# Paged attention: one rotary projection instead of two, halves swapped on ScalarE, second batch interleaved with the row maxima

**Profile.** The page is one execution under the profiler, slowest core; times in us unless marked ns, Lnnn a source line. Parts: engine busy times, 40 slices in busy tenths (PEclk is TensorE's granted clock), DMA queues, the critical chain, the costliest instruction groups (busy, mean ns, idle before and its releaser), DMA issues. The chain is left out here.

```text
span 2687.8 us, 36609 instructions
## 1 busy us (share of the span) xinstructions
PE 2408.5 (90%) x14277; PEld 1684.7 (63%) x14277; DVE 1423.6 (53%) x2475; ACT 945.1 (35%) x1801; POOL 495.3 (18%) x422
## 2 busy tenths in 40 slices
PE   6987778789999799889999998789998899999888
PEld 4665655333337778756667667656776577777764
DVE  8996979388853511155655654641010555465543
ACT  4453657336672132243432341312111322122132
POOL 3342320220111144210100011122221311000010
PEclk8998989879999799999999999789999999999989
DMA  3003200264420166423221320312330300000000
GB/s 116 1 1 103 70 32 1 45 163 64 73 46 14 60 234 228 152 80 101 84 83 45 89 67 9 127 34 102 106 102 25 102 13 18 13 19 12 1 34 32
DMA packets 77661, 181.48 MB, mean 68 GB/s; under 512 B 16935, under 2 KB 41129, under 8 KB 71946
## 3 DMA queue, kind: packets, MB, share of 16 engines
q1 hardware_dynamic: 64596, 126.74, 16.7%
q0 software_dynamic: 10368, 50.01, 5.5%
q10 hardware_dynamic: 2542, 2.62, 0.3%
HBM read 149.51 MB, written 25.43 MB: 65 GB/s over the span
## 5 line engine op out<-in xcount | busy, mean ns | idle before, releaser
L1660 PE MATMUL L_ffn_h_ps<-L_ffn_xgT,L_ffn_w 128*128 128x512 f32 (+2 forms) x992 | 229.0, 386 | 3.4 <-DVE L_ffn_xgT L1743 1.4
L1672 PE MATMUL L_ffn_y_ps<-L_ffn_w,L_ffn_h 128*128 128x256 f32 x1008 | 222.5, 380 | 4.8 <-issue 3.9
L1718 ACT ACTIVATE L_ffn_h<-L_ffn_h_ps,L_ffn_w 128x640 f32<-128x640 f32 (+2 forms) x184 | 101.5, 552 | 344.2 <-PE L_ffn_h_ps L1660 342.5
L1672 PEld LDWEIGHTS L_ffn_y_ps<-L_ffn_w,L_ffn_h 128*128 128x128 f32 x1008 | 189.7, 190 | 33.1 <-issue 8.3
L1660 PEld LDWEIGHTS L_ffn_h_ps<-L_ffn_xgT,L_ffn_w 128*128 128x128 f32 x992 | 152.3, 190 | 79.4 <-issue 63.1
L542 DVE TENSOR_REDUCE L_attn_neg<-L_attn_Y 128x1 f32<-128x512 f32 (+3 forms) x304 | 179.8, 653 | 30.3 <-PE L_attn_Y L416 30.1
L512 ACT ACTIVATE L_attn_room<-L_attn_Y 128x1024 f32<-128x1024 f32 (+1 forms) x192 | 145.8, 812 | 61.8 <-PE L_attn_Y L466 61.4
L1752 DVE TENSOR_TENSOR L_ffn_yg<-L_ffn_y_ps,L_ffn_w 128x256 f32<-128x256 f32 x63 | 26.7, 424 | 223.5 <-PE L_ffn_y_ps L1672 223.5
L1743 DVE COPY L_ffn_xgT<-L_ffn_t_ps 128x256 f32<-128x256 f32 x63 | 24.5, 420 | 207.9 <-PE L_ffn_t_ps L1647 207.9
L416 PE MATMUL L_attn_Y<-L_attn_K,L_attn_Q 104*128 104x512 bf16 (+3 forms) x384 | 111.4, 357 | 14.0 <-DVE L_attn_neg L542 12.2
L1793 POOL DMA_INDIRECT token_outputs<-L_ffn_yg,puts x63 | 61.8, 982 | 320.6 <-DVE L_ffn_yg L1752 320.6
(11 more groups left out here) (589 smaller groups left out, 5076.3 us busy)
## 6 DMA issues: line engine op xcount, KB each, us to landing
L_ffn_w<-in_L_ffn_w SPq DMA_DIRECT2D x8, 2180.0 KB, 9.0
L_attn_bc<-decays SPq DMA_DIRECT2D x32, 512.0 KB, 6.2
L_attn_bp<-decays SPq DMA_DIRECT2D x32, 256.0 KB, 7.0
L_attn_Q<-L_attn_q_parts SPq DMA_DIRECT2D x48, 128.0 KB, 4.5
L_attn_K<-L_attn_k_parts SPq DMA_DIRECT2D x48, 128.0 KB, 6.4
L_attn_first_w<-in_L_attn_w SPq DMA_DIRECT2D x8, 640.0 KB, 4.0
L_attn_w<-in_L_attn_w SPq DMA_DIRECT2D x8, 640.0 KB, 4.0
L_attn_v_all<-zero SPq DMA_DIRECT2D x1, 4096.0 KB, 21.4
```

The costliest lines, as they stand in the source:

```text
L1660: ins = nc.tensor.matmul(h_ps[f % 2][:, lo // CW, 0:hi - lo], w1[g % NB][:, kt, f * P:(f + 1) * P], xgT[u][:, kt, lo:hi], start=kt == 0, s ...
L1672: ins = nc.tensor.matmul(y_ps[k % 2][:], h[:, f, t * P:(t + 1) * P], w2[g % NB][:, f, :], start=f == 0, stop=f == FT - 1)
L1718: nc.scalar.activation(h[:, f, 0:n], h_ps[f % 2][:].rearrange("p c n -> p (c n)")[:, 0:n], func, bias=b1[g % NB][:, f:f + 1]).then_inc(sem ...
```

**Old kernel.**

| what | value |
|---|---|
| time, median of 3 (range) | 2692.53 us (2684.27 to 2694.2) |
| profiled execution, its own time | 2689.54 us |
| profiled execution, span | 2687.8 us |
| first projection matmul of this stage starts | 489.44 us |
| first row maximum starts on VectorE, after the last addition of the rotary products | 562.75 us |
| last maximum of item 0 merged (VectorE L550) | 584.52 us |
| weights and inputs of the next stage: SyncE issues them (L371, L3068) | 574.56 to 583.34 us |
| first exponential (ScalarE L512) | 592.49 us |
| stretch 505 to 536 us: PE, DVE, ACT, POOL busy | 25.07, 13.11, 11.21, 17.37 us |
| stretch 536 to 574 us: the same, and the share of DMA busy | 30.60, 26.18, 10.30, 17.36 us, 0.92 |
| stretch 574 to 600 us: PE and DVE busy, granted clock | 23.99, 24.04 us, 0.61 |

**Reference program.**

```python
def _apply_rope(x, cos, sin):
    x1 = x[..., 0::2]
    x2 = x[..., 1::2]
    c = cos[None, :, None, :]
    s = sin[None, :, None, :]
    out = jnp.stack([x1 * c - x2 * s, x1 * s + x2 * c], axis=-1)
    return out.reshape(x.shape)
B, T, E = x.shape
H = N_HEAD
D = E // H
q = (x @ wq).reshape(B, T, H, D)
lat = x @ w_down
k = (lat @ wk_up).reshape(B, T, H, D)
v = (lat @ wv_up).reshape(B, T, H, D)
cos, sin = _rope_tables(T, D, x.dtype)
q = _apply_rope(q, cos, sin)
k = _apply_rope(k, cos, sin)
scale = 1.0 / jnp.sqrt(jnp.asarray(D, x.dtype))
scores = jnp.einsum('bqhd,bkhd->bhqk', q, k) * scale
pages = jnp.arange(T) // PAGE_SIZE
allowed = pages[None, :] <= pages[:, None]
scores = jnp.where(allowed[None, None], scores, jnp.finfo(scores.dtype).min)
attn = jax.nn.softmax(scores, axis=-1)
out = jnp.einsum('bhqk,bkhd->bqhd', attn, v).reshape(B, T, E)
return out @ wo
```

**Change tried.** Queries and keys are projected once, with the channels in such an order that the two members of a rotary pair lie 64 partitions apart. ScalarE copies the upper half of the result to the lower half of another buffer and the lower to the upper, and that buffer takes the place of the second projection. In the first batch VectorE takes the first of the two subtractions from GpSimd. PSUM is used in slots of one unit. Each unit is stored with four transfers of 32 partitions in place of two of 64; queries and keys of the same heads now come one after the other, so that items 0 and 1 are loaded after unit 1 and item 2 after unit 3. The last three products of the second batch come between the row maxima of item 0, and so do the last two rotary sums on VectorE.

```diff
-    wq = early.tiles["wq"].rearrange("p k (r d) -> p k r d", r=2)
-    wk, wv, wdown, cos, sin = [early.tiles[n] for n in ("wk", "wv", "wdown", "cos", "sin")]
+    wq, wk, wv, wdown, cos, sin = [early.tiles[n] for n in ("wq", "wk", "wv", "wdown", "cos", "sin")]
...
-                    src = parts_dram[which][part:part + 1, it:it + 1, :, :].rearrange("c i (j d) t -> (c i d) j t", d=DH)
+                    src = parts_dram[which][part:part + 1, it:it + 1, :, :].rearrange("c i (d j) t -> (c i d) j t", d=DH)
...
+        NUNIT = NR + 3
+        LAT, VS, ROTS = 0, (3, 4), (1, 2, 5, 6)
+        place_of = lambda u: u // NR * NUNIT + ROTS[u % NR]
+        PER_STORE = 16 * 4
+        UNITS_OF = lambda it: it // NG * 2 + it % NG // 2 + 1
+
+        def slot(n):
+            return Y[1][:, n % 2, :, :]
...
-            for b in range(B):
-                for r in range(NR):
-                    if b == 1 and r < SLOTS:
-                        sp.wait_ge(stored[r // 2], 16 * NR)
-                        load(sp, r)
-                    sp.wait_ge(part_done[2], b * NR + r + 1)
-                    for g in range(2):
-                        it = b * NG + r % 2 * 2 + g
-                        sp.dma_start(parts_dram[r // 2][:, it:it + 1, :, :].rearrange("c i p t -> p (c i) t"),
-                                     parts[g * G * DH:(g + 1) * G * DH, r % 2, :, :]).then_inc(stored[r % 2], 16)
+            for u in range(B * NR):
+                sp.wait_ge(part_done[2], u + 1)
+                for g in range(2):
+                    it = u // NR * NG + u % NR // 2 * 2 + g
+                    for half in range(2):
+                        sp.dma_start(parts_dram[u % 2][:, it:it + 1, half * 32:half * 32 + 32, :].rearrange("c i p t -> p (c i) t"),
+                                     parts[half * 64 + g * 32:half * 64 + g * 32 + 32, u % 2, :, :]).then_inc(stored[u % 2], 16)
+                if u in (1, 3):
+                    for par in range(2):
+                        sp.wait_ge(stored[par], PER_STORE * (u // 2 + 1))
+                    for it in ((0, 1) if u == 1 else (2,)):
+                        load(sp, it)
...
+        def query(pe, b, mt):
+            n = place_of(b * NR + 2 * mt)
+            slot_free(pe, n)
+            for c in range(2):
+                for kt in range(KT):
+                    mm = nc.tensor.matmul(slot(n)[:, c, :], wq[:, kt, mt * P:(mt + 1) * P],
+                                          xT[:, kt, bass.ds(b * T + c * CW, CW)], start=kt == 0, stop=kt == KT - 1)
+            mm.then_inc(projected, 1)
...
+            latent(pe, 0)
+            query(pe, 0, 0)
+            key(pe, 0, 0)
+            value(pe, 0, 0)
+            value(pe, 0, 1)
+            query(pe, 0, 1)
+            key(pe, 0, 1)
+            latent(pe, 1)
+            query(pe, 1, 0)
+            key(pe, 1, 0)
+            value(pe, 1, 0)
...
+        def swap_halves(act, u):
+
+            n = place_of(u)
+            act.wait_ge(projected, n + 1)
+            if u >= 2:
+                act.wait_ge(full_done, u - 1)
+            y = slot(n).rearrange("p c n -> p (c n)")
+            nc.scalar.copy(rot[0:64, u % 2, :], y[64:128, :])
+            nc.scalar.copy(rot[64:128, u % 2, :], y[0:64, :]).then_inc(swapped, 1)
+
+        def first_part(act, u):
+            act.wait_ge(full_done, u + 1)
+            if u >= 2:
+                act.wait_ge(stored[u % 2], PER_STORE * (u // 2))
+            nc.scalar.copy(parts[:, u % 2, 0, :], full[:, u % 2, :]).then_inc(part_done[0], 1)
+
+        def second_part(act, u):
+            act.wait_ge(rest_done, u + 1)
+            nc.scalar.copy(parts[:, u % 2, 1, :], rest[:, u % 2, :]).then_inc(part_done[1], 1)
...
+            latent_copy(act, 0)
+            swap_halves(act, 0)
+            swap_halves(act, 1)
+            first_part(act, 0)
+            value_copy(act, 0, 0)
+            second_part(act, 0)
+            first_part(act, 1)
+            value_copy(act, 0, 1)
+            second_part(act, 1)
+            swap_halves(act, 2)
+            swap_halves(act, 3)
+            first_part(act, 2)
+            second_part(act, 2)
+            latent_copy(act, 1)
+            first_part(act, 3)
+            swap_halves(act, 4)
+            second_part(act, 3)
+            swap_halves(act, 5)
+            first_part(act, 4)
+            value_copy(act, 1, 0)
+            second_part(act, 4)
+            first_part(act, 5)
+            second_part(act, 5)
+            value_copy(act, 1, 1)
+            for u in (6, 7):
+                swap_halves(act, u)
+                first_part(act, u)
+                second_part(act, u)
...
+        def plain(dve, u):
+            dve.wait_ge(swapped, u + 1)
+            if u >= 2:
+                dve.wait_ge(rest_done, u - 1)
+            nc.vector.tensor_tensor(full[:, u % 2, :], slot(place_of(u)).rearrange("p c n -> p (c n)"), cos,
+                                    ALU.mult).then_inc(plain_done, 1)
+
+        def rotated(dve, u):
+            nc.vector.tensor_tensor(rot[:, u % 2, :], rot[:, u % 2, :], sin, ALU.mult).then_inc(rot_done, 1)
+            dve.wait_ge(plain_done, u + 1)
+            dve.wait_ge(rot_done, u + 1)
+            nc.vector.tensor_tensor(full[:, u % 2, :], full[:, u % 2, :], rot[:, u % 2, :],
+                                    ALU.add).then_inc(full_done, 1)
+
+        def subtract_first(eng, op, u):
+            eng.wait_ge(part_done[0], u + 1)
+            if u >= 2:
+                eng.wait_ge(part_done[2], u - 1)
+            op.tensor_tensor(rest[:, u % 2, :], full[:, u % 2, :], parts[:, u % 2, 0, :], ALU.subtract).then_inc(rest_done, 1)
 
         def projections_on_vector(dve):
             dve.wait_ge(early.loaded, early.all)
-            for b in range(B):
-                for r in range(NR):
-                    n = b * NR + r
-                    y = Y[UNIT_OF[r] % 2]
-                    dve.wait_ge(projected, b * NUNIT + UNIT_OF[r] + 1)
-
-                    dve.wait_ge(part_done[2], b * NR + max(0, r - 1) if r else b * NR)
-                    nc.vector.tensor_tensor(full[:, r % 2, :], y[:, 0, :, :].rearrange("p c n -> p (c n)"), cos,
-                                            ALU.mult).then_inc(plain_done, 1)
-                    nc.vector.tensor_tensor(rot[:, r % 2, :], y[:, 1, :, :].rearrange("p c n -> p (c n)"), sin,
-                                            ALU.mult).then_inc(rot_done, 1)
-                    dve.wait_ge(plain_done, n + 1)
-                    dve.wait_ge(rot_done, n + 1)
-                    nc.vector.tensor_tensor(full[:, r % 2, :], full[:, r % 2, :], rot[:, r % 2, :],
-                                            ALU.add).then_inc(full_done, 1)
+            for u in (0, 2):
+                plain(dve, u)
+                rotated(dve, u)
+                plain(dve, u + 1)
+                subtract_first(dve, nc.vector, u)
+                rotated(dve, u + 1)
+                subtract_first(dve, nc.vector, u + 1)
+            for u in (NR, NR + 1):
+                plain(dve, u)
+                rotated(dve, u)
...
+                if u >= NR:
+                    subtract_first(pool, nc.gpsimd, u)
+                pool.wait_ge(part_done[1], u + 1)
+                nc.gpsimd.tensor_tensor(parts[:, u % 2, 2, :], rest[:, u % 2, :], parts[:, u % 2, 1, :],
+                                        ALU.subtract).then_inc(part_done[2], 1)
...
             for n in range(NU):
                 row_max(pe, 0, n)
+                if n == 7:
+                    value(pe, 1, 1)
+                if n == 15:
+                    query(pe, 1, 1)
+                if n == 25:
+                    key(pe, 1, 1)
...
             for n in range(NU):
                 maximum(0, n)
+                for u, at in ((6, 19), (7, 29)):
+                    if n == at:
+                        plain(dve, u)
+                        rotated(dve, u)
```

More of the change, by code:

```diff
@@ L145, in paged_early @@
     room = weights.enter_context(nc.sbuf_tensor("L1_attn_room", [P, 4096], F32))
-    return v_all, weights, room, Early(nc, "L1_attn", A, {"wdown": tile(KT, P), "wq": tile(KT, 2 * D), "wv": tile(D), "wk": tile(2, D),
+    return v_all, weights, room, Early(nc, "L1_attn", A, {"wdown": tile(KT, P), "wq": tile(KT, D), "wv": tile(D), "wk": tile(D),
                                                           "cos": tile(T), "sin": tile(T)}, room=room)
@@ L197, in load @@
                 for n, part in enumerate(PARTS[which]):
-                    src = parts_dram[which][part:part + 1, it:it + 1, :, :].rearrange("c i (j d) t -> (c i d) j t", d=DH)
+                    src = parts_dram[which][part:part + 1, it:it + 1, :, :].rearrange("c i (d j) t -> (c i d) j t", d=DH)
                     sp.dma_start(stack[n * DH:(n + 1) * DH, par, :, :], src).then_inc(stack_loaded[par], 16)
         oT = m.sb("oT", [P, NI, T])
-        full, rot, rest, latT = oT[:, 0:2, :], oT[:, 2:4, :], oT[:, 4:6, :], oT[:, 6, :]
```

(102 more changed lines are left out.)

**Effect.** Change in run time: +0.27%.

The changed kernel takes 2704.05 us, median of 10 runs (2697.1 to 2708.98); beside it, on the same chips, the kernel before takes 2694.16 us (2684.27 to 2703.5). The ratio is 1.0027 with a 95% interval of 1.0014 to 1.0039 (the two medians divided give 1.0037, inside it): a little slower, clear of noise, and inside half a per cent. The profiled execution of the changed kernel is the fastest of its ten (2697.1 us, mean granted clock 0.941); the six above 2703 us had 0.933 to 0.936, and no trace shows where they lost the rest. The raw median lies above the top of the predicted range (2702); the ratio times the 2692.53 us that the prediction started from is 2699.8, inside it.

What follows compares the result with a forecast made beforehand. A chain from rotary product to store and load, not TensorE, was taken to bound the stage; maxima end 4.5 us earlier but the first exponential some 4 us later, weighed to near +1 us: 2693 us, range 2678 to 2702.

Steps and rivals of the forecast that it cites:

- the 21 us of projections: Rotary product to row maxima, 503 to 563 us: halving projections takes some 21 us off TensorE, which does not bound it.
- an engine that waits anyway: TensorE from 503 to 563 us, said to wait on a chain from product through casts and subtractions to store and load.
- The first batch and the start of the maxima: Item 0 loaded before the second batch is split: maxima can start near 539 us, 24 us earlier than before.
- the 4.98 us of six early query loads: Loading item 0 after unit 1's store: 9 us of issue, of which the six query transfers are 4.98.
- The gain used up by a store: Second batch: unit 2's store behind the loads delays unit 4; maxima end near 580 us, gaining 4.5 on 584.5.
- The order of the queue: Items 0 and 1 are issued together until about 540 us, with unit 2's store behind them.
- the landing: Time from a store's issue to its landing, taken as 4.6 us for unit 1's store.
- The transfer of the maxima, the main cause: After the last split near 581.5 us, four stores and 8.8 us of loads precede it: 592.7 us instead of 588.17.
- the delay of the first exponential: End of the stage: the first exponential comes some 4 us later; everything behind keeps its pace.
- The hedge: On the sum: stores may land sooner than assumed, so the first exponential's some 4 us loss is weighed to near +1 us.
- the chain it had followed: Late last split, then SyncE's stores and next-stage loads, then the transfer of the maxima: first exponential some 4 us later.
- The strongest way to the other side: Stores land quickly, VectorE stays busy, maxima end near 568 us, their transfer moves up 12 us or more: 2680 us.

**Why the prediction came out as it did.**

**What bounds the stage.** The prediction said that TensorE does not bound this stretch and that the 21 us of projections taken off it bring nothing by themselves. From 505 to 600 us TensorE's busy time fell from 79.7 us (25.07 + 30.60 + 23.99) to 57.9 (22.53 + 23.42 + 11.92), and the kernel took 7 us longer, so the saving did not reach the time. But the premise, an engine that waits anyway, was wrong for part of the stretch. In the kernel before, the windows view has TensorE busy without a break from 529 to 551 us, and the timeline has VectorE waiting 11.08 us for a double projection:

```profile
529.00:551.00 22.00, 22.00 (x60) 11.20 (x59) 5.79 (x5) 6.96 (x9) 8.88 (x5) 0.98 0.68 144
...
538.47 1.22 DVE L296 TENSOR_TENSOR L_attn_oT<-L_attn_Y,L_attn_room 128x1024 f32<-128x1024 f32 x1 [11.08 <-PE L_attn_Y L236]
```

With 6.57 us at 513.37 and 6.64 at 548.79 such waits made up 24.3 us. What the shorter projections are worth by themselves, the two traces do not separate: the end of the stage was decided elsewhere, by a store and by the order of SyncE's transfers.

**The first batch and the start of the maxima.** Forecast: unit 1 split at 516 us, its store landed near 523, the first maximum near 539. Measured: split done at 517.14 (515.02 + 2.12), loads of item 0 begun at 521.52, first maximum at 539.73. The time is right, partly by luck. The loads of item 0 were issued in 5.6 us (2.63 + 2.99) and not 9: the prediction took the 4.98 us of six early query loads before, while the same six took 2.67 us at 650.11 us in that kernel. So the first row-maximum matmul ran at 535.83, 3 us ahead of the forecast, and VectorE came to its result late, being busy with unit 5's rotary sum until 539.8.

**The gain used up by a store.** Forecast: the store of unit 2 is held back behind the loads of items 0 and 1, so that unit 4 is split late, the last rotary sum comes near 575 us and the maxima end near 580. Measured: 577.67 (576.44 + 1.23) and 582.48. The wait is there: ScalarE idled for 15.7 us before the cast of unit 4, 13.1 of them after the sum to be cast was ready. The order of the queue, which the prediction named, held the store back from 526.33, when its data were ready, to 533.27, and not to 540. The larger part was a term that it had too small, the landing: 14.1 us and not 4.6. When the store was issued, half of the 3.15 MB of the 24 loads ahead of it was still to be moved, the loads went at 133 GB/s until 545 us, and the DMA share was 0.95 to 1.04 from 521 to 541. Two errors of 7 and 9.5 us cancelled almost wholly, which is luck. VectorE shows the effect: from 539.73 to 582.48 us it did some 22 us of maxima and 7.4 us of rotary sums, and idled for 13.4 us in four waits (2.20, 6.07, 2.53 and 2.64). The Trainium skill, in "DMA: Bandwidth & Descriptors", section "Queues, rings and completion order", states that on each DMA engine descriptors are consumed in ring order; by that rule a store behind such a backlog waits for it, and the trace agrees, with 14.1 us in place of 4.6.

**The transfer of the maxima, the main cause.** Forecast: the last split ends at 581.5 us instead of 573.3, the next stage's loads stand between it and the transfer of the maxima, and that transfer starts near 592.7 instead of 588.17. Measured: 584.22, and a start at 593.19. Here too errors cancelled: the split was 2.7 us later than forecast, but the four stores and fourteen loads behind it were through in 8.95 us, where the prediction counted 11.2 (2.4 + 8.8). This order is the main cause of the measured outcome as far as two traces can show it: the maxima were ready at 587.70 us, 0.45 us earlier than before, and were sent 5.5 us after that, behind fourteen loads that nothing waits for yet. They were ready only 0.45 us earlier, though their merging began 2.04 us earlier: its first step, begun while GpSimd still worked on the last split, took 1.78 us instead of 0.19.

**The term that was missing.** The prediction took the delay of the first exponential as some 4 us, equal to the delay of the transfer. It was 6.55: 5.02 of start and 1.53 more until the first score matmul, since the transfer now also runs right behind those loads on the DMA engines. Its landing took 3.4 us, where that of the same transfer in the kernel before took 1.9, the median of all such transfers. The tile view of the changed kernel (nanoseconds minimum, median, maximum, first and last start; then the landing) has both:

```profile
L482 SPq DMA_DIRECT2D L_attn_Q<-L_attn_negT x24: 503/591/627, 593.2 to 794.6; - x24
...
DMA to landing us min/median/max: 1.8/1.9/3.4
```

**The hedge.** Having worked out a loss of about 4 us, the prediction moved its sum to +1 us, in case the stores landed sooner than assumed. That weighing failed. It went against the chain it had followed, and the assumption it doubted was off in the other direction: the two stores that held up the second batch landed in 14.1 us, three times the assumed 4.6. Without the hedge the sum would have been some 2697 us (2692.5 + 4.5), with the missing 1.5 us 2698.5, against 2699.8 by the ratio. So the forecast of 2693 us lay within the range partly because the range was wide, and it named the cause of a loss that its sum then left out. The strongest way to the other side (VectorE busy throughout, 2680 us) did not come about: VectorE idled for the 13.4 us named above while the second batch was late.

**What to carry to other kernels.**

Follow the queue that issues transfers as one would an engine: work moved later on it drags along everything written behind it, and a small urgent transfer (24 KB here, three of 8 KB) belongs ahead of bulk loads that nobody awaits yet, though no kernel here tried that. Where a store frees a buffer that the next unit needs, count its landing from the bytes ahead of it on the DMA engines, not from the median of a quieter stretch. And a stage that starts its second half 23 us sooner gains only what is left at the last wait; here that was nothing. Before calling an engine free, look at it stretch by stretch: TensorE was busy for all of 22 us in the middle of a stage that was said not to need it.

**What was not expected of the hardware.**

Loads of the same 128 KB moved at different rates. The windows view of the kernel before, its early loads, and one group of its later ones:

```profile
537.00:546.00 9.00, 9.00 (x30) 5.50 (x29) 3.58 (x3) 2.99 (x5) 1.01 (x1) 1.00 0.99 208
...
651.00:657.50 6.50, 6.37 (x45) 2.33 (x41) 5.68 (x10) 4.94 (x7) 0.00 (x0) 1.00 1.04 141
```

The changed kernel, the same view, the loads of items 0 and 1 and a later group:

```profile
522.00:545.00 23.00, 15.34 (x42) 8.12 (x41) 19.82 (x18) 8.07 (x8) 4.25 (x2) 0.78 1.03 137
...
657.00:663.50 6.50, 6.37 (x46) 2.33 (x41) 5.68 (x10) 4.94 (x7) 0.00 (x0) 1.00 1.04 150
```

At a DMA share of 1 the early stretch before moved 208 GB/s, that after 137. Not all of the 208 are loads: of the 1.87 MB moved in those 9 us at most 1.57 MB belong to the 12 loads issued there. The new order of channels lets each partition's four rows of 2 KB be read in one piece, and the packets agree: from 489 to 600 us, 638 of 7015 are of 8 KB or more after (7015 - 6377), 61 of 8486 before (8486 - 8425). "Perfetto Trace Analysis", section "DMA Optimizations", in the Trainium skill, says that batching 2 KB transfers into larger ones, 4 or 8 KB, can raise throughput a great deal. The page speaks of transfers; here each stays at 128 KB and only its pieces grow, and no great gain is seen: 2 KB pieces moved 208 and 141 GB/s, 8 KB pieces 137 and 150. Since the later groups move nearly alike in both kernels (141 and 150), the size of the pieces does not explain the 208 either. What does is open. The kernel before issued its early query loads more slowly (4.98 us for six against 2.63), and which of these things is cause and which effect the traces do not tell.

A second thing stands in both traces. Sums and products of VectorE that read two operands in SBUF and begin while GpSimd subtracts take longer than their usual 1.2 us. The changed kernel, timeline:

```profile
531.68 2.12 POOL L400 TENSOR_TENSOR L_attn_parts<-L_attn_oT,L_attn_parts 128x1024 bf16<-128x1024 f32 x1 [5.35 <-ACT L_attn_parts L330]
531.71 3.18 DVE L370 TENSOR_TENSOR L_attn_oT<-L_attn_oT,L_attn_room 128x1024 f32<-128x1024 f32 x1
```

This one ends 1.09 us after GpSimd's. Those at 508.41 and 524.29 us took 3.12 us each, and in the kernel before those at 519.42 and 554.85 took 1.99 and 2.00; all four end 1.07 to 1.09 us after GpSimd's. Products that read one operand from PSUM did not stretch: 1.21 us at 560.29 in the kernel before, in the middle of a subtraction. The first step of the merging, 1.78 us instead of 0.19, fits this pattern.
